# A graph network with an FP8 FFN: a split first load, a new order of the second step and a new end

## The diff under test

At the start the first x comes in two DMAs of two tiles; VectorE makes u of tiles 0 and 1, then the mask, then tiles 2 and 3; ScalarE makes u_hi by tiles, and the first edge sums go tile by tile ahead of the transposes of W1. TensorE runs 26 transposes of the identity, which nobody reads, once the identity is there. The base of graph 0 is added right behind u_low(0), with b2 fetched earlier. In the second step VectorE makes u of graph 2, ScalarE only its high part, and relu and m2_high alternate there.

At the end, means and maxima of the last graph are taken tile by tile on centred values while its outputs are added; v of the last graph is normalised inside the FFN. Eleven and twelve more transposes of the identity stand before the FFN's products and before the last one. The last product writes four banks, and its outputs are added and stored in halves. ADDED falls from 9 to 8.

```diff
-    ADDED = 9
+    ADDED = 8
...
+            def fetch_first_x():
+                for q in range(PAIRS):
+                    sp.dma_start(x1[:, 0, 2 * q:2 * q + 2, :], x_dram[0][:, 2 * q:2 * q + 2, :]).then_inc(x_first_in[q], 16)
...
-                wait(sp, x_in[g % 4], 16 * (g // 4))
+                wait(sp, x_in[g % 4], 16 * (g // 4 - (g % 4 == 0)))
...
-            fetch_x(0)
+            fetch_first_x()
...
+            sp.dma_start(b2_all[:, :], b2.partition_broadcast(PART)).then_inc(b2_in, 16)
...
-            sp.dma_start(b2_all[:, :], b2.partition_broadcast(PART)).then_inc(b2_in, 16)
...
-            for g in range(ADDED, G):
+            for g in range(ADDED, G - 1):
...
+            for q in range(PAIRS):
+                sp.wait_ge(out_done, G - ADDED + q)
+                sp.dma_start(out_dram[G - 1][:, 2 * q:2 * q + 2, :], x1[:, G - 1, 2 * q:2 * q + 2, :]).then_inc(out_stored, 16)
...
-                pool.wait_ge(u_hi_done, g + 1)
+                pool.wait_ge(u_done, TILES * (g + 1))
+                pool.wait_ge(u_hi_done, TILES + g)
...
+            u_low(0)
             edge_weight_parts()
-            u_low(0)
+            make_base(0)
...
-                if n == 0:
-                    base_first_half(0)
-
-                    pool.wait_ge(w2_done, 1)
-                    base_second_half(0)
...
+            def u_high_of_2():
+                act.wait_ge(x_shift_done, 1)
+                act.wait_ge(p_psum, TILES * 2)
+                for t in range(TILES):
+                    ins = nc.scalar.activation(u_hi[:, t, 0:D], x1[:, 2, t, :], ACT.Identity, bias=x_shift[:, t:t + 1], scale=x_rstd[:, t:t + 1])
+                ins.then_inc(u_hi_done, 1)
...
+            def centre_last(t):
+                act.wait_ge(v_moments, G + t)
+                nc.scalar.activation(last_neg_mean[:, t:t + 1], v_mv[:, t, 0:1], ACT.Copy, scale=-1.0).then_inc(last_neg_mean_done, 1)
+                act.wait_ge(last_neg_mean_done, t + 1)
+                nc.scalar.activation(centred[:, t, :], x1[:, G - 1, t, :], ACT.Identity, bias=last_neg_mean[:, t:t + 1]).then_inc(centred_done, 1)
...
+            for t in range(TILES):
+                act.wait_ge(u_done, t + 1)
+                nc.scalar.activation(u_hi[:, t, 0:D], u_of(0)[:, t, :], ACT.Copy).then_inc(u_hi_done, 1)
             edge_weights()
-            u_high(0)
...
+                if n == G + 1:
+                    for t in range(TILES):
+                        centre_last(t)
+                if live(n - 2) and n < G + 1:
...
-                    make_u(2)
-                    u_high(2)
+                    u_high_of_2()
+                    relu(1, 0)
+                    m2_high(1, 0)
+                    r_high(1, 0)
+                    m2_high(1, 1)
+                    relu(1, 1)
+                    m2_high(1, 2)
+                    r_high(1, 1)
+                    m2_high(1, 3)
+                    for t in (2, 3):
+                        relu(1, t)
+                        r_high(1, t)
+                    negative_mean(1)
+                    square(1, 0)
+                    square(1, 1)
+                    return
...
+                if n == 2:
+                    for t in range(TILES):
+                        normalise_v(G - 1, t)
...
+                if g == 0 and t % 2 == 0:
+                    dve.wait_ge(x_first_in[t // 2], 16)
...
-            def largest_v_from_x1(g):
-                nc.vector.tensor_reduce(extremes[:, 0, :], x1[:, g, :, :], AX.X, ALU.max).then_inc(extremes_done, 1)
...
-                dve.wait_ge(v_shift_done, g + 1)
-                link(nc.vector.tensor_tensor(extremes, extremes, v_rstd.unsqueeze(1).to_broadcast([PART, 2, TILES]), ALU.mult))
-                link(nc.vector.tensor_tensor(extremes, extremes, v_shift.unsqueeze(1).to_broadcast([PART, 2, TILES]), ALU.add))
-                nc.vector.tensor_reduce(v_amax[:, g:g + 1], extremes, AX.XY, ALU.max, apply_absolute_value=True).then_inc(v_amax_done, 1)
+            def last_mean(t):
+                dve.wait_ge(v_six_done, TILES * (G - 1) + t + 1)
...
+                nc.vector.bn_aggr(v_mv[:, t, :], v_six[:, t, :]).then_inc(v_moments, 1)
...
+            def largest_centred(t):
+                dve.wait_ge(centred_done, t + 1)
+                nc.vector.tensor_reduce(largest[:, t:t + 1], centred[:, t, :], AX.X, ALU.max, apply_absolute_value=True).then_inc(largest_done, 1)
...
+            def largest_last_v():
+                dve.wait_ge(largest_done, TILES)
+                dve.wait_ge(v_rstd_done, G)
+                link(nc.vector.tensor_tensor(largest[:, :], largest[:, :], v_rstd[:, :], ALU.mult))
+                nc.vector.tensor_reduce(v_amax[:, G - 1:G], largest[:, :], AX.X, ALU.max).then_inc(v_amax_done, 1)
...
+            make_u(0, (0, 1))
             make_mask(0)
+            make_u(0, (2, 3))
...
-                    ffn_magnitude()
...
+                if n == 1:
+                    make_u(2)
...
+                if n == 1:
+                    ffn_magnitude()
...
+                        if n == G and t > 0:
+                            last_mean(t - 1)
+                        if n == G and t > 1:
+                            largest_centred(t - 2)
...
-            v_aggregate(G - 1)
-            largest_v_from_x1(G - 1)
+            last_mean(TILES - 1)
+            largest_centred(TILES - 2)
+            largest_centred(TILES - 1)
+            largest_last_v()
...
+            def last_out(q):
+                dve.wait_ge(last_y_psum, q + 1)
+                row = x1[:, G - 1, 2 * q:2 * q + 2, :]
+                nc.vector.scalar_tensor_tensor(row, last_y[:, 2 * q:2 * q + 2, :], ffn_scale[:, 7:8], row, ALU.mult, ALU.add).then_inc(out_done, 1)
...
+                if n < ADDED + 2:
...
+            ffn_subtract(G - 1)
             ffn_plain_out(G - 2)
-            ffn_plain_out(G - 1)
+            last_out(0)
+            last_out(1)
...
-                transpose_w1()
...
-                pe.wait_ge(u_hi_done, 1)
-                for j in range(TILES):
-                    edge_sums(0, j, ("hi",), last=False)
-                    if j == 0:
-                        first_maxima()
+                for k in range(TILES):
+                    pe.wait_ge(u_hi_done, k + 1)
+                    for j in range(TILES):
+                        nc.tensor.matmul(p_bank(0, j)[:, 0:D + 1], H[0][:, k, PART * j:PART * (j + 1)], u_hi[:, k, 0:D + 1],
+                                         start=(k == 0), stop=False)
+                transpose_w1()
+                first_maxima()
...
+            for _ in range(26):
+                nc.tensor.transpose(bank[5][:, 0:PART], ident[:, :], ident[:, :])
...
+            def last_product():
+                pe.wait_ge(q_low_done, G)
+                pe.wait_ge(q_sum_done, G)
+                for k in range(DT):
+                    if k == 1:
+                        pe.wait_ge(q_last_done, 1)
+                    for t in range(TILES):
+                        ins = nc.tensor.matmul(last_y[:, t, :], qT[(G - 1) % 2][:, k, PART * t:PART * (t + 1)], wq[:, k, :],
+                                               start=(k == 0), stop=(k == DT - 1))
+                        if k == DT - 1 and t % 2 == 1:
+                            ins.then_inc(last_y_psum, 1)
...
+            for _ in range(11):
+                nc.tensor.transpose(bank[2][:, 0:PART], ident[:, :], ident[:, :])
...
+                if n == G - 2:
+
+                    pe.wait_ge(q_sum_done, G - 1)
+                    for _ in range(12):
+                        nc.tensor.transpose(bank[4][:, 0:PART], ident[:, :], ident[:, :])
+            last_product()
```

More of the change, by code:

```diff
@@ L123, in adjacency_gnn_then_fp8_ffn @@
         v_var, v_rstd, v_neg_mean, v_shift = small(TILES), small(TILES), small(TILES), small(TILES)
-        v_amax, extremes = small(G), small(2, TILES)
+        v_amax, largest, last_neg_mean = small(G), small(TILES), small(TILES)
         w_amax, w_amax_all, w_safe, w_pow2, w_inv, w_mul = small(4), small(4), small(4), small(4), small(4), small(4)
@@ L192, in adjacency_gnn_then_fp8_ffn @@
         vT_banks = [psum[:, 4 + 2 * p:6 + 2 * p, :] for p in range(2)]
-        y_banks = [psum[:, 2 * (g % 2):2 * (g % 2) + 2, :] for g in range(G - 1)] + [vT_banks[(G - 2) % 2]]
+        y_banks = [psum[:, 2 * (g % 2):2 * (g % 2) + 2, :] for g in range(G - 1)]
+        last_y = psum[:, 4:8, 0:D]
+        centred = h[:, 0:2, :].rearrange("p a f -> p (a f)").rearrange("p (k d) -> p k d", k=TILES)
         ffn_amax_bank = bank[0]
@@ L216, in adjacency_gnn_then_fp8_ffn @@
         x_six_done, x_moments, x_var_done, x_rstd_done = sem("x_six_done"), sem("x_moments"), sem("x_var_done"), sem("x_rstd_done")
-        x_shift_done = sem("x_shift_done")
+        x_shift_done, x_first_in = sem("x_shift_done"), [sem(f"x_first_in{q}") for q in range(PAIRS)]
         u_done, u_hi_done, u_lo_done, base_half, base_done = (
@@ L234, in adjacency_gnn_then_fp8_ffn @@
```

(79 more changed lines are left out.)

## The computation

```python
def hypergraph_conv(x, adj, W, b):
    H = (adj != 0).astype(x.dtype)
    w = adj.reshape(N, -1)[:, :C]
    xw = einsum('ncd,hd->nch', x, W)
    Dn = 1 / einsum('nce,ne->nc', H, w)          # 0 where the sum is not positive
    Be = 1 / H.sum(axis=1)
    m = Be[:, :, None] * einsum('nce,nch->neh', H, xw)
    return Dn[:, :, None] * einsum('nce,neh->nch', H, m) + b

u = layernorm(x)
h = layer_norm(relu(hypergraph_conv(u, adj, W1, b1)), gamma, beta)
x = x + u + hypergraph_conv(h, adj, W2, b2)
v = layernorm(x)
x_scale, w_scale = 448 / max|v|, 448 / max|ffn_w|
out = x + matmul(fp8(v * x_scale), fp8(ffn_w * w_scale)) / (x_scale * w_scale)
```

## Baseline

| | before |
|---|---|
| median of 3 runs | 482.16 us (481.29 to 482.64) |
| profiled execution | 483.38 us, span 481.6 us |
| busy PE / DVE / ACT / POOL | 443.9 / 367.8 / 337.6 / 360.8 us |
| PE busy from 90 to 400 us | 310.00 of 310.00 us |
| granted clock 430 to 440 us | 0.51 |

### One profiled run, no edit

How to read it: one execution, slowest core, us unless ns; L and a number is a source line. 1 busy time by engine, 2 the same in 40 slices (tenths; PEclk the granted TensorE clock), 3 DMA queues, 4 the chain that set the end, 5 groups by cost and what they waited for, 6 DMA issues and landing times.

```text
span 481.6 us, 9991 instructions
## 1 busy us (share of the span) xinstructions
PE 443.9 (92%) x3484; PEld 327.1 (68%) x3484; DVE 367.8 (76%) x1042; ACT 337.6 (70%) x725; POOL 360.8 (75%) x406
## 2 busy tenths in 40 slices
PE   4898799999999999999999999999999999848873
PEld 2465476777777777686868686868677776737652
DVE  5787587968686868787878787777777666688996
ACT  2684967787868687778787878777777858436850
POOL 4568788888888897979797979797979765214884
PEclk9999899999999999999999999999999999967998
DMA  6973736767666757494849393739353322100997
GB/s 257 280 175 90 207 57 184 125 204 104 154 154 159 148 140 169 128 179 116 182 86 222 84 212 78 187 70 190 61 148 51 82 40 58 30 1 0 186 229 286
DMA packets 112851, 66.37 MB, mean 138 GB/s; under 512 B 103952, under 2 KB 104848, under 8 KB 110752
## 3 DMA queue, kind: packets, MB, share of 16 engines
q1 hardware_dynamic: 111472, 60.97, 53.9%
q0 software_dynamic: 1296, 4.72, 5.2%
q10 hardware_dynamic: 32, 0.03, 0.0%
HBM read 27.43 MB, written 13.11 MB: 84 GB/s over the span
## 4 chain that ended last, share of the span: by engine, by line
PE 76%; DVE 9%; POOL 6%; issue 4%; ACT 2%; DMA 1%; SPq 0%; DVEq 0%; POOLq 0%; ACTq 0%
PE banks L1114 10%; PE banks L1241 6%; PE banks L1242 6%; PE banks L1185 5%; PE banks L1187 5%; PE banks L1186 5%; PE banks L1204 5%; PE banks L1168 5%; PE banks L1203 5%; PE banks L1169 5%; PE banks L1194 5%; PE banks L1195 5%; PE banks L1193 5%; DVE r_parts L1075 3%; POOL HT L484 1%
## 5 line engine op out<-in xcount | busy, mean ns | idle before, releaser
L417 POOL TENSOR_TENSOR r_parts<-h,r_parts 128x512 f16<-128x512 f32 x64 | 74.2, 1160 | 50.8 <-ACT r_parts L548 50.8
L1185 PE MATMUL banks<-w_hi,rT_hi 128*128 128x256 f16 x256 | 69.8, 273 | 2.5 <-DVE beta_w L923 1.3
L839 DVE SCALAR_TENSOR_TENSOR h<-banks,rows,b_all 128x512 f32<-128x512 f32 x64 | 47.7, 750 | 29.0 <-PE banks L1195 29.0
L1187 PE MATMUL banks<-w_hi,rT_lo 128*128 128x256 f16 x256 | 69.8, 273 | 0.0
L1186 PE MATMUL banks<-w_lo,rT_hi 128*128 128x256 f16 x256 | 69.8, 273 | 0.0
L1114 PE MATMUL banks<-u_hi,H 128*128 128x257 f16 x256 | 56.8, 280 | 1.0 <-POOL u_lo L365 1.0
L1241 PE MATMUL banks<-m_hi,HT 128*128 128x256 f16 x240 | 54.9, 277 | 2.2 <-DVE m_lo L844 2.2
L520 ACT ACTIVATE m_hi<-banks,rows 128x256 f16<-128x256 f32 x64 | 30.1, 474 | 37.8 <-DVE rows L780 37.8
L1114 PE MATMUL banks<-u_lo,H 128*128 128x256 f16 x256 | 55.4, 273 | 0.0
L1242 PE MATMUL banks<-m_lo,HT 128*128 128x256 f16 x240 | 54.9, 278 | 0.0
L1203 PE MATMUL banks<-rT_lo,H 128*128 128x256 f16 x240 | 53.3, 272 | 1.1 <-POOL rT_lo L413 1.1
(11 more groups left out here) (190 smaller groups left out, 1212.2 us busy)
## 6 DMA issues: line engine op xcount, KB each, us to landing
v<-in_adj_dram SPq DMA_DIRECT2D x16, 1024.0 KB, 6.4
x<-in_x_dram SPq DMA_DIRECT2D x16, 512.0 KB, 7.3
out_dram<-x SPq DMA_DIRECT2D x16, 512.0 KB, 7.9
out_dram<-x POOLq DMA_DIRECT2D x9, 512.0 KB, 7.0
v<-in_L_gnn_W_dram SPq DMA_DIRECT2D x2, 512.0 KB, 5.3
rT_hi<-r_parts SPq DMA_TRANSPOSE x64, 4.1
rT_lo<-r_parts SPq DMA_TRANSPOSE x64, 2.5
b_all<-in_L_gnn_b_dram SPq DMA_DIRECT2D x1, 256.0 KB, 7.4
```

Source lines behind the costliest of these rows:

```text
L417: nc.gpsimd.tensor_tensor(r_lo[:, t, :], h[:, t, :], r_hi[:, t, :], ALU.subtract).then_inc(r_lo_done, 1)
L1185: nc.tensor.matmul(dst, rT_hi[:, t, k, :], w2_hi[:, k, :], start=(k == 0), stop=False)
L1187: ins = nc.tensor.matmul(dst, rT_lo[:, t, k, :], w2_hi[:, k, :], start=False, stop=(k == FT - 1))
```

## Forecast, written ahead of the run

TensorE was taken to be busy all the time between step 2 and the FFN, so earlier gains reach the end. Minus 4.4 us at step 2's start and minus 1.7 in the FFN, about minus 6, gave 476.2 us, range 473.5 to 479.0.

## Timing with the edit

The kernel needs nearly the same time, 0.35% less.

The kernel takes 480.83 us (median of 20 runs, 479.35 to 481.44) against 482.05 us before (20 runs). The ratio is 0.9965, with a 95% interval of 0.9955 to 0.9975: about 1.7 us less (1.2 to 2.2), where 6 us less were forecast; the two medians differ by 1.2 us. The profiled execution took 480.89 us with a span of 479.0 us. That of before took 483.38 us, 1.3 us above its median, so the two traces differ by 2.6 us. Spans of the kernel before run from 479.2 to 481.7 us in the executions on record, and the traced one has 481.6; which stage holds its excess, one trace cannot tell.

A forecast was written before the change was run, and what follows sets the result against it.

The forecast's parts named there:

- the 4.4 us at the start of step 2: Step 1: without TensorE's waits, and with graph 1 starting later, step 2 begins near 57.3 instead of 61.71 us.
- the 1.7 us of the FFN: FFN: net gain from faster products, halved additions and store and a faster clock, less an extra round and the maxima.
- the largest item: Step 1: GpSimd adds graph 0's residual base, 2.32 and 2.35 us, before inverting the standard deviations the second layer awaits.
- the first edge sums 0.9 us earlier: Start: first edge sums come about 0.9 us earlier, a gain that mostly vanishes behind GpSimd.
- The extra round: FFN: eight instead of nine accumulated outputs make one more round of 3.1 instead of 2.4 us, costing 0.7.
- The maxima of the last graph: FFN: these maxima, interleaved with additions on VectorE, cost about 0.4 us.
- The clock at the FFN's start: FFN's start: a faster clock saves up to 1 us.
- 2.0 us expected (0.9, 0.6 and 0.5): FFN's end: idle transposes and halves save about 0.9 on the last product and 0.6 on VectorE's last addition, half store 0.5.
- Halving the last store: FFN's end: the half store saves about 0.5 us.

## Afterwards

### Why the prediction was wrong in size

The forecast was faster, by 6 us; it was faster by 1.7. The main cause of the measured gain is step 1, where TensorE no longer waits: from the products with W2 to the start of step 2 it takes 17.79 instead of 23.09 us. Of those 5.3 us the start had already cost 1.9, and step 2 took 1.3 back. In the forecast's terms, the 4.4 us at the start of step 2 came as 3.4, only 2.1 of them passed step 2, and the 1.7 us of the FFN came as 0.5.

- **Step 1 (right in size, wrong in its main item).** The forecast let TensorE do the products, edge sums and outputs without waits, about 17.5 us; they took 17.79. It called the base of graph 0 the largest item. With the base alone put back at the end of step 0, this stretch took 19.65 us and the kernel 1.2 us more than the changed one, so the base is worth 1.9 us here; the other 3.4 came with the rest of the change, the new order on ScalarE and VectorE by the trace. The outputs' wait of 2.20 us for ScalarE, after which their matmuls had run at 0.42 instead of 0.27 us each (granted clock 0.50), was 0.53 us with the base put back and gone with the whole change. What each line of that order is worth was not tried.

- **The start (right in direction, too small, wrong in cause).** The forecast had graph 1 start 1 to 1.5 us later, because the base overruns GpSimd's idle time by about 1 us, and had the first edge sums 0.9 us earlier. Graph 1 came 1.9 us later. The step that failed is the first edge sums: they came no earlier (10.31 us against 10.17), as they need the mask, and the mask starts when the adjacency lands, at 8.98 us against 8.86 before. What was put behind the mask and these sums (half of u, GpSimd's u_lo, the transposes and maxima of W1) only moved back, and the node sums of graph 0 began at 17.93 instead of 15.83 us. GpSimd was late too, with gamma's scaling at 19.58 instead of 17.73 us, but the base alone is not the cause: with only the base taken away from the start, graph 1's edge sums still began at 30.60 instead of 30.82 us. With the old order of the start and the base left early, they began at 29.08 us, GpSimd still waited 0.72 us for gamma, and the kernel took 1.6 us less. Which part of that order costs the time was not tried.

- **Step 2 (the step that was left out).** The forecast took everything that TensorE wins at step 1 to reach the end, because TensorE was busy all the time from step 2 on. The step that failed is that GpSimd was close behind it. Its chain, from the low part of r of graph 1 over the base and row scales of graph 2 to the low part of xw, began at 53.27 us, only 0.7 us earlier than before (53.95). It came out at 77.9 us (80.0 before, with a pause of 1.22 us for VectorE in it), and TensorE waited 0.62 and 0.57 us for it. With the low part of u and the base of graph 2 moved into GpSimd's idle time before that chain, the waits were gone and the kernel took 1.3 us less.

- **The FFN (terms mis-sized).** The extra round costs 0.61 us, as forecast (0.7): with nine accumulated outputs again the FFN is 0.61 us shorter. The maxima of the last graph were to cost 0.4 and won 0.36: from the first addition of the last graph's outputs to ScalarE's first absolute values it is 8.05 instead of 8.41 us. The clock at the FFN's start, counted at about 0.8 us in the sum, won nothing: the transposes of graph 3 take 1.97 us with and without the eleven idle ones, as TensorE waited 2.44 us behind them and the granted clock fell to 0.50. The last product does run at the full rate (1.16 instead of 1.90 us), but the tail was bounded by VectorE, whose only pause there before was 0.61 us; of 2.0 us expected (0.9, 0.6 and 0.5) the tail won 0.70. Halving the last store won nothing: 3.1 us pass from the last addition to the end of the span in both.

By the traces the four terms make 2.6 us: -1.9, +5.3, -1.3 and +0.5. The traced execution of before lay 1.3 us above its median, and that of the changed kernel at its own, which leaves the 1.2 us by which the medians differ; the ratio says 1.7 us, and its interval holds both (1.2 to 2.2). So one or more of the four terms is larger in this pair of traces than on the median, and which is open.

### What to carry to other kernels

A busy time of 100% on one engine does not say that time won ahead of it arrives: look at how far the next engine's chain lies behind, since here GpSimd's chain let 2.1 of 3.4 us through. Before work is moved ahead of a wait, read what ends the wait; work put behind a load that is still on its way only moves back. At a tail, add up the engine that never pauses: the waits of the others were worth little more than its own pauses here (0.70 us won, 0.61 us of pause).

### What the runs showed of the hardware

Twenty-six idle transposes in the first microseconds gave the first edge sums the full clock for about 1 us only. Four more transposes follow, then TensorE was idle for 3.92 us, and at 11.2 us, about 1 us into the edge sums, the granted clock fell to 0.50, which is 1.2 GHz; the eight transposes of W1 took 1.91 us, about as long as before (1.97). The Trainium skill, TensorE: Matmul & The Clock Gate, section "What's actually happening", says that the throttled state is the default and that activity releases it. The trace agrees in that the full clock came back only at about 14.7 us, with TensorE at work since 10.31 us. Behind the twelve idle transposes before the last product TensorE was idle for 0.68 us, and the granted clock was 1.00 in that product; before, it had been idle for 1.97 us ahead of its last sixteen matmuls, and the granted clock fell to 0.50 in them. Whether the kernel is better off without the transposes of the start was not tried.

GpSimd's multiplications of 128x4 elements take 0.20 us when VectorE lets them and about 1 us beside a large addition of VectorE. Two of them in GpSimd's timeline in step 2 of the changed kernel:

```profile
67.72 1.00 POOL L401 TENSOR_TENSOR rows<-rows 128x4 f32<-128x4 f32 x1
...
71.04 0.20 POOL L405 TENSOR_TENSOR rows<-rows 128x4 f32<-128x4 f32 x1
```

VectorE's timeline at the same time:

```profile
67.45 1.22 DVE L786 TENSOR_TENSOR v<-v,b_all 128x1024 f32<-128x1024 f32 x1
```

The Trainium skill, SBUF — State Buffer, section "Terms", says that VectorE and GpSimd hold a pair of SBUF ports exclusively for a whole instruction, and that the other one blocks. The rows agree: 1.00 us beside an addition of 1.22 us that reads two tensors, both ending at 68.7 us, and 0.20 us once the additions are done. The first of the two took 0.20 us in step 1 too (at 42.97 us), with no such addition beside it. This lengthens GpSimd's row scales in step 2, which TensorE waits for.
